# Layer 0's value parts in place, and the first output norm's sums on GpSimd, in a four-layer graph network

## The diff under test

Layer 0's values stay where they are, and the high half of each float32 (every second bfloat16 element) is the high part; the remainder is written to a second float32 area, and its high halves are the middle part. The four ScalarE copies per graph and their semaphores go; the area of values has one slot more, and the heads' results are written one slot further down. GpSimd squares `region`, adds the 8 tiles up (4, 2, 1) and adds the graph to a running tile `bnacc` of 128 columns; TensorE sums columns once, in the tail. Small tail buffers move into a tile of the late stream. The second product of the tail for `K2` stands inside the last output product. The orders of all engines are new.

```diff
-        early.vf = sb("early_vf", [P, VF + VF * 3 // 2], F32)
+        VF, VS = NT * H * 2 * E, NT * (H + 1) * 2 * E
+        early.vf = sb("early_vf", [P, VS + VF + VF // 2], F32)
...
+        def upper(ap):
+            return ap.bitcast(BF16).rearrange("p (t n two) -> p t n two", t=NT, two=2)[:, :, :, 1]
+        values0, rest0 = early.vf[:, 0:VS], early.vf[:, VS:VS + VF]
+        slots0 = values0.rearrange("p (t h c) -> p t h c", t=NT, h=H + 1)
+        Vf0, S0 = slots0[:, :, 1:, :], slots0[:, :, 0:H, :]
+        R0 = rest0.rearrange("p (t h c) -> p t h c", t=NT, h=H)
+        hi0 = upper(values0).rearrange("p t (h c) -> p t h c", h=H + 1)[:, :, 1:, :]
+        mid0 = upper(rest0).rearrange("p t (h c) -> p t h c", h=H)
+        low0 = early.vf[:, VS + VF:].bitcast(BF16).rearrange("p (t h c) -> p t h c", t=NT, h=H)
+        V0 = (hi0, mid0, low0)
...
             def cut1(g, k):          # VectorE
-                wait(early, g, "v_hi", k + 1)
-                nc.vector.tensor_tensor(Vf0[:, :, :, c], Vf0[:, :, :, c], V0[:, :, :, 0, c], ALU.subtract)\
-                    .then_inc(early.S["v_rest"], 1)
+                link(nc.vector.tensor_tensor(R0[:, :, :, c], Vf0[:, :, :, c], hi0[:, :, :, c], ALU.subtract))
             def cut2(g, k):          # VectorE
-                wait(early, g, "v_mid", k + 1)
-                nc.vector.tensor_tensor(V0[:, :, :, 2, c], Vf0[:, :, :, c], V0[:, :, :, 1, c], ALU.subtract)\
+                nc.vector.tensor_tensor(low0[:, :, :, c], R0[:, :, :, c], mid0[:, :, :, c], ALU.subtract)\
                     .then_inc(early.S["v_ready"], 1)
...
             def mask(g, i):          # TensorE; head likewise with V0[q][:, j, h, :]
-                                                V0[:, j, :, q, E:2 * E], start=(j == 0 and q == 0),
+                                                V0[q][:, j, :, E:2 * E], start=(j == 0 and q == 0),
...
+            def gstat(g):            # GpSimd, in place of TensorE's and ScalarE's
+                wait(late, g, "region", 1)
+                nc.gpsimd.tensor_tensor(square, region, region, ALU.mult).then_inc(late.S["squares"], 1)
+                wait(late, g, "squares", 1)
+                for s, v in ((1, square), (0, region)):
+                    if s == 0:
+                        wait(late, g, "g_full", 1)
+                    k = 4 * (1 - s)
+                    for i, n in enumerate((4, 2, 1)):
+                        nc.gpsimd.tensor_tensor(v[:, 0:n, :], v[:, 0:n, :], v[:, n:2 * n, :], ALU.add)\
+                            .then_inc(late.S["folds"], 1)
+                        wait(late, g, "folds", k + i + 1)
+                    nc.gpsimd.tensor_tensor(bnacc[:, s, :], bnacc[:, s, :], v[:, 0, :], ALU.add)\
+                        .then_inc(late.S["folds"], 1)
+                    wait(late, g, "folds", k + 4)
...
             def greg(g):             # VectorE
-                nc.vector.tensor_tensor(square, region, region, ALU.mult).then_inc(late.S["region"], 1)
...
             def gout(g):             # ScalarE
+                wait(late, g, "folds", 4)
             def gend(g):             # VectorE
-                go(nc.vector.tensor_tensor(bnacc[:, :], bnacc[:, :], bn_g[:, :], ALU.add))
+                wait(late, g, "folds", 8)
...
             def gstat(g):            # TensorE: removed
-                for s, src in ((0, region), (1, square)):
-                    for t in range(NT):
-                        last = nc.tensor.matmul(o[:, s:s + 1], src[:, t, :], ones[:, 0:1], start=(t == 0),
-                                                stop=(t == NT - 1))
...
             def gout(g):             # TensorE
+                        if f and j == HT and g.off == B - 1:
+                            pe.wait_ge(t_scale, 1)
+                            nc.tensor.matmul(early.gen[0:PAIRS, 0, 0:F], tcol, K2s[:, :], start=True, stop=True)\
+                                .then_inc(t_petk, 1)
...
+                        for s in range(2):
+                            last = nc.tensor.matmul(early.mps[:, 0, s:s + 1], bnacc[:, s, :], ones[:, 0:1], start=True,
+                                                    stop=True)
+                        last.then_inc(t_stat, 1)
...
 # orders; TensorE around the late output product
-L gagg 6, L gagg 7, A tp 1 1, A proj 1, A bc 1, L gstat, L gq, A rows 1, A mean 1, L gout, C tr 0,
+L gagg 6, L gagg 7, L gq, A tp 1 1, A proj 1, A bc 1, L gout, A rows 1, C tr 0, A mean 1, A wt 1 0,
 # GpSimd
-L rng 2, A sel 0, ..., A sel 6, C a8 0, C a8 1, C a8 2, C a8 3, C a8 4, A rng 1, C a8 5, C a8 6, C a8 7, A sel 7, C rng 0
+L rng 2, A sel 0, ..., A sel 6, C a8 0, C a8 1, A rng 1, L gstat, C a8 2, C a8 3, C a8 4, A sel 7, C a8 5, C a8 6, C rng 0, C a8 7
```

More of the change, by code:

```diff
@@ L28 @@
 EARLY = dict(ln_var=1, ln_log=1, rstd=1, nmr=1, h_ready=2, res_h=1, gen_full=27, gen_free=27, mean_lhs=2, f2_range=2,
-             f2_gmax=2, args=2, exps=3, v_full=2, v_hi=2, v_rest=2, v_mid=2, v_ready=4, bcast=8, act_cmp=8, mplus=16,
+             f2_gmax=2, args=2, exps=3, v_ready=4, bcast=8, act_cmp=8, mplus=16,
              slot_full=26, act_slot=26, weights=8, tile_done=7, mneg=4, eexp=4, xc_ready=2)
-LATE = dict(ln_var=3, ln_log=3, rstd=3, nmr=3, h_ready=6, gen_full=37, gen_free=37, mean_lhs=1, f2_range=2, f2_gmax=2,
+LATE = dict(ln_var=3, ln_log=3, rstd=3, nmr=3, h_ready=6, gen_full=36, gen_free=36, mean_lhs=1, f2_range=2, f2_gmax=2,
             args=2, exps=4, v_ready=4, weights=16, tile_done=14, mneg=2, eexp=2,
-            g_full=1, g_hi=2, g_rest=2, g_mid=2, g_ready=2, x3_ready=1, region=1)
+            g_full=1, g_hi=2, g_rest=2, g_mid=2, g_ready=2, x3_ready=1, region=1, squares=1, folds=8)
 PREP = dict(adj_conv=8, at_full=8, at_ready=8, a8_done=8, deg_ready=1)
-CHAIN_FIRST, CHAIN_TURN = 172, 444
+CHAIN_FIRST, CHAIN_TURN = 175, 446
 class Graph:
@@ L57 @@
 L wt 2 1, L wt 2 2, L wt 2 3, A mask 5, A mask 6, A mask 7, A head 0 0, A head 0 1, A head 1 0,
-A head 1 1, A head 2 0, L tp 3, A head 2 1, A head 3 0, L proj 3, L bc 3, A head 3 1, L wt 3 0, L wt 3 1,
-L wt 3 2, L wt 3 3, A head 4 0, A head 4 1, A head 5 0, A head 5 1, A head 6 0, L tp 4, A head 6 1,
-L gproj, A head 7 0, A head 7 1, L gagg 0, L gagg 1, L gagg 2, A tp 1 0, L gagg 3, L gagg 4, L gagg 5,
-L gagg 6, L gagg 7, A tp 1 1, A proj 1, A bc 1, L gstat, L gq, A rows 1, A mean 1, L gout, C tr 0,
@@ L62 @@
-A wt 1 0, A wt 1 1, C tr 1, A wt 1 2, C tr 2, A wt 1 3, C tr 3, C tp 0, C tr 4, C proj 0, C rows 0,
-C tr 5, C mean 0, C tr 6, C tr 7
+A head 1 1, A head 2 0, L tp 3, A head 2 1, L proj 3, A head 3 0, L bc 3, A head 3 1, L wt 3 0, L wt 3 1,
+L wt 3 2, L wt 3 3, A head 4 0, A head 4 1, A head 5 0, A head 5 1, A head 6 0, L tp 4, L gproj,
+A head 6 1, A head 7 0, A head 7 1, L gagg 0, L gagg 1, L gagg 2, L gagg 3, A tp 1 0, L gagg 4, L gagg 5,
+L gagg 6, L gagg 7, L gq, A tp 1 1, A proj 1, A bc 1, L gout, A rows 1, C tr 0, A mean 1, A wt 1 0,
@@ L64 @@
+A wt 1 1, C tr 1, A wt 1 2, C tr 2, A wt 1 3, C tp 0, C tr 3, C proj 0, C tr 4, C rows 0, C tr 5, C tr 6,
+C tr 7, C mean 0
 """,
     act="""
[L66 to L74, removed]
@@ L75 @@
-L gstat, L gq, C ln 0 1, L gout, C tr 0, C tr 1, C lin 0, C tr 2, A mean 1, A out1 1, C tr 3, C tp 0,
-A post3 1 0, C proj 0, A post3 1 1, C tr 4, C rows 0, C arg 0, C tr 5, C tr 6, C cut1 0, C tr 7,
-C mean 0
+A sel 0, L ln 2 0, A mask 0, L ln 2 1, C conv 0, L lin 2, A mask 1, L tp 2, A mask 2, C conv 1, L proj 2,
+L rows 2, L arg 2, L mean 2, A sel 1, A mask 3, A mask 4, C conv 2, C conv 3, L out1 2, A mask 5,
+L post3 2 0, A mask 6, L post3 2 1, L ln 3 0, A mask 7, L ln 3 1, A head 0 0, A head 0 1, A sel 2,
@@ new lines @@
+A head 1 0, L lin 3, A head 1 1, A sel 3, A head 2 0, L tp 3, A sel 4, L proj 3, A head 2 1, L arg 3,
+A head 3 0, A head 3 1, A sel 5, L out1 3, A head 4 0, L post3 3 0, A sel 6, L post3 3 1, A head 4 1,
+L ln 4 0, L ln 4 1, A head 5 0, C conv 4, L lin 4, L tp 4, A sel 7, A head 5 1, L gproj, A head 6 0,
+L gcut1 0, A head 6 1, L gcut2 0, C conv 5, A comb3 0, A head 7 0, A head 7 1, C conv 6, L gagg 0,
+L gagg 1, L gagg 2, L gagg 3, A tp 1 0, L gagg 4, C conv 7, L gagg 5, A comb3 1, L gagg 6, L gagg 7,
@@ L78 @@
+A tp 1 1, C ln 0 0, L gcut1 1, A proj 1, L gcut2 1, A rows 1, A arg 1, L gq, L gout, C ln 0 1, A mean 1,
+C tr 0, C tr 1, C lin 0, C tr 2, A out1 1, C tp 0, C tr 3, C proj 0, A post3 1 0, C tr 4, A post3 1 1,
+C rows 0, C arg 0, C tr 5, C tr 6, C tr 7, C mean 0
 """,
     dve="""
-A cut2 0, L ln 2 0, L ln 2 1, A val 0 1, L lin 2, A sel 0, L rows 2, A cut1 1, L rng 2, L arg 2, L val 2,
+A cut2 0, L ln 2 0, A val 0 1, L ln 2 1, L lin 2, A sel 0, A cut1 1, L rows 2, L rng 2, L arg 2, L val 2,
 L wt 2 0, L wt 2 1, A cut2 1, L wt 2 2, L wt 2 3, A sel 1, L post2 2 0, L post2 2 1, L post3 2 0,
@@ L83 @@
 L wt 3 1, L wt 3 2, L wt 3 3, A sel 5, L post2 3 0, L post2 3 1, L post3 3 0, L post3 3 1, L ln 4 0,
-L ln 4 1, A sel 6, L lin 4, A sel 7, A comb1 0, A comb2 0, L gcut1 0, A comb3 0, L gcut2 0, A comb1 1,
```

(72 more changed lines are left out.)

3 lines of the change are left out of this document (removed).

## The program it belongs to

```python
h = relu(layernorm(x)); x = x + L0(h, adj)   # 8-head attention, then 1-head attention
h = relu(layernorm(x)); x = x + L1(h, adj)   # 1-head attention, elu
h = relu(layernorm(x)); x = x + L2(h, adj)   # 1-head attention
h = relu(layernorm(x)); x = x + L3(h, adj)
# L3: w = row softmax of the transposed 0/1 adjacency (a mean over the neighbours)
region = matmul(w, features)
region = matmul(region, kernel_1) + bias_1
region = batch_norm(region, gamma_1, beta_1)      # mean and variance over all graphs and nodes
people = matmul(w.T, region)
people = matmul(people, kernel_2) + bias_2
people = batch_norm(people, gamma_2, beta_2)
```

## Where the time went without the edit

| | before |
|---|---|
| time, median of 3 runs | 1856.38 us (1854.93 to 1861.3) |
| profiled execution: own time, span | 1856.12 us, 1854.2 us |
| TensorE matmul busy | 1531.4 us, 83% |
| TensorE weight load busy | 1314.8 us, 71% |
| VectorE busy | 1413.7 us, 76% |
| ScalarE busy | 917.7 us, 49% |
| GpSimd busy | 198.1 us, 11% |
| mean granted TensorE clock | 0.92 of full speed |
| chain that ended last | PE 50%, DVE 30%, issue 12%, ACT 6% |

### One profiled run, no edit

The page is one execution under the profiler, slowest core; times in us unless marked ns, Lnnn a source line. Parts: engine busy times, 40 slices in busy tenths (PEclk is TensorE's granted clock), DMA queues, the critical chain, the costliest instruction groups (busy, mean ns, idle before and its releaser), DMA issues.

```text
span 1854.2 us, 51868 instructions
## 1 busy us (share of the span) xinstructions
PE 1531.4 (83%) x21620; PEld 1314.8 (71%) x21620; DVE 1413.7 (76%) x2535; ACT 917.7 (49%) x1788; POOL 198.1 (11%) x171
## 2 busy tenths in 40 slices
PE   1695699897989699897989799897989799884677
PEld 1495579874987579874987579874987589864553
DVE  3587799957998589968998589957998589955324
ACT  4553645547554645647554645637554645522314
POOL 2020111021002010021002010021002011000000
PEclk9897899998999899998999899998999999997778
DMA  5001000200011100210011100200001000004003
GB/s 163 24 26 36 12 24 3 71 35 18 9 37 36 36 24 3 71 35 23 4 37 36 36 24 3 71 35 12 14 26 46 12 1 2 3 12 147 1 4 91
DMA packets 45777, 60.40 MB, mean 33 GB/s; under 512 B 4577, under 2 KB 34529, under 8 KB 45537
## 3 DMA queue, kind: packets, MB, share of 16 engines
q1 hardware_dynamic: 45536, 56.98, 10.2%
HBM read 45.81 MB, written 11.01 MB: 31 GB/s over the span
## 4 chain that ended last, share of the span: by engine, by line
PE 50%; DVE 30%; issue 12%; ACT 6%; DMA 1%; SPq 0%; POOL 0%; DVEq 0%; POOLq 0%; ACTq 0%
PE early_mps L1220 12%; PE late_gen L1255 8%; PE early_mps L1203 7%; PE early_mps L1255 5%; PE late_gen L1313 4%; DVE early_m L924 4%; PE early_gen L1167 4%; DVE late_ring L943 3%; DVE early_m L931 2%; PE late_gen L1291 2%; PE early_gen L1255 2%; DVE xres L1017 1%; DVE early_hn L952 1%; DVE early_vf L913 1%; PE late_gen L1155 1%
## 5 line engine op out<-in xcount | busy, mean ns | idle before, releaser
L1220 PE MATMUL early_mps<-early_vf,early_m 128*128 128x66 bf16 x12288 | 407.3, 195 | 42.2 <-ACT early_vf L628 26.3
L1220 PEld LDWEIGHTS early_mps<-early_vf,early_m 128*128 128x128 fp8e4 x12288 | 403.1, 99 | 49.7 <-issue 48.9
L1203 PE MATMUL early_mps<-early_vf,ADJ 128*128 128x264 bf16 x1536 | 203.7, 294 | 79.3 <-DVE early_vf L913 74.7
L1255 PE MATMUL late_gen<-late_hn,late_ring 128*128 128x129 f32 x2048 | 232.8, 276 | 24.0 <-DVE late_ring L943 24.0
L1255 PEld LDWEIGHTS late_gen<-late_hn,late_ring 128*128 128x128 f32 x2048 | 229.9, 192 | 27.9 <-DVE late_ring L943 18.2
L924 DVE TENSOR_SCALAR early_m<-early_fb,early_nf 128x1024 fp8e4<-128x1024 f32 x320 | 236.8, 807 | 15.7 <-issue 9.5
L1203 PEld LDWEIGHTS early_mps<-early_vf,ADJ 128*128 128x128 fp8e4 x1536 | 153.3, 101 | 124.9 <-issue 83.2
L614 ACT ACTIVATE early_m<-early_fb,early_bigf 128x1024 uint8<-128x1024 f32 x192 | 206.2, 1140 | 30.2 <-PE early_mps L1220 26.5
L943 DVE SCALAR_TENSOR_TENSOR late_ring<-late_ht,late_fac,ADJ 128x1024 f32<-128x1024 f32 x128 | 155.7, 1275 | 3.2 <-PE late_gen L1255 3.2
L931 DVE TENSOR_TENSOR early_m<-early_m,ADJ 128x1024 uint32<-128x1024 uint32 x128 | 151.8, 1228 | 2.3
L465 POOL PARTITION_BROADCAST early_fb<-early_rows x64 | 90.2, 1410 | 480.7 <-DVE early_m L931 467.8
(11 more groups left out here) (241 smaller groups left out, 2302.0 us busy)
## 6 DMA issues: line engine op xcount, KB each, us to landing
adj_in<-in_adj SPq DMA_DIRECT2D x64, 512.0 KB, 3.9
xres<-in_x SPq DMA_DIRECT2D x8, 512.0 KB, 4.5
gt_dram<-late_hn SPq DMA_DIRECT2D x7, 512.0 KB, 3.3
early_vf<-gt_dram SPq DMA_DIRECT2D x14, 256.0 KB, 4.8
x_dram<-xres SPq DMA_DIRECT2D x6, 512.0 KB, 5.5
ADJ<-x_dram SPq DMA_DIRECT2D x6, 512.0 KB, 8.0
out<-ADJ SPq DMA_DIRECT2D x12, 256.0 KB, 3.4
out<-xres SPq DMA_DIRECT2D x4, 256.0 KB, 3.7
```

The costliest lines, as they stand in the source:

```text
L1203: last = nc.tensor.matmul(early.mps[:, i % 2, 0:H * E], AT[:, g.par, j, i * P:(i + 1) * P], V0[:, j, :, q, E:2 * E], start=(j == 0 and q = ...
L1220: last = nc.tensor.matmul(early.mps[:, k % 2, i * 2 * E:(i + 1) * 2 * E], early.M[:, h % 2, j, (HT * f + i) * P:(HT * f + i + 1) * P], V0[ ...
L1255: last = nc.tensor.matmul(banks[b][:, c:c + E1], tile[:, i * P:(i + 1) * P], st.V1[:, j, :], start=(j == 0 and i == tiles[0]), stop=(j == ...
```

## Measured

The kernel now needs 0.85% less time.

| | before | after |
|---|---|---|
| time, median | 1857.49 us (4 runs, 1854.93 to 1861.3) | 1843.34 us (4 runs, 1841.79 to 1843.53) |
| ratio of after to before | | 0.9915 (95% interval 0.990 to 0.993) |
| span of the profiled execution | 1854.2 us | 1839.7 us |

The kernel became 0.85% faster, 14 us, where 41 us were forecast. The first fence is the page of the changed kernel: busy time and share of each engine, then two of its costliest groups, which answer to the earlier trace rows.

A forecast was written before the change was run, and what follows sets the result against it. The prediction took one chain alternating between engines, not any engine's total, as the bound. Savings of 27, 18 and 5 us less 8 us left 42 us, of which it took 41: 1815 us, range 1794 to 1844 us.

The forecast's parts named there:

- What bounds the kernel: Around the change, one chain that alternates between engines; TensorE idles 74.7 us over 8 graphs before the masked matmuls.
- Value parts in place: Before the masked matmuls, dropping ScalarE's copies shortens TensorE's wait by 3.4 us per graph, 27 us for 8 graphs.
- Sums off TensorE: Ahead of the large output product, TensorE's column sums go: 18 us for seven graphs, about 5 us for the last.
- The bound of 2.5 us: Per graph, from VectorE finishing the last split part (801.3 us) to the output product's start (803.8 us).
- GpSimd's new work beside VectorE: About 3,000 more elements per partition per graph while VectorE makes split parts: a loss of 1 us per graph, 8 us.
- New orders: The changed orders of the engines were taken to add nothing to the time.
- The way to a slower kernel: Head and mask matmuls, 611 us busy, stream every second bf16 element; 10% longer would give near 1876 us.

## Review

### Why the prediction had the direction right and the size wrong

The main cause of the outcome: the change gives GpSimd tensor_tensor operations in every graph, between operations over partitions, and GpSimd reloads its code wherever it turns from one kind to the other. In the loop that is twice per graph, each time with a pair of MODIFY_POOL_CONFIG instructions. The second reload began only when the input of layer 0's maximum over partitions was ready, and this maximum stands in the chain that the kernel waits for: the maximum, the factors, the values, their parts, the masked matmuls. VectorE waited 36.3 us for it, against 5.9 us before. With the reload moved to an idle stretch of GpSimd, by one small operation, the changed kernel takes 1804.3 instead of 1843.3 us. So the reload costs 39 us, while the rest of the change is worth 53.6 us (1857.9 minus 1804.3). The kernel before with nothing but one column of tensor_tensor per graph takes 1900.5 us, 43 us more.

That the measured 1843.3 us lies inside the forecast range of 1794 to 1844 us is luck: no reload was in the forecast, and its 39 us were offset by savings that were forecast too small.

The Trainium skill states in GPSIMD Engine Reference, section 2.1 Instruction dispatch, that the first call to freshly loaded code pays about 6 us behind the `MODIFY_POOL_CONFIG`, without an instruction in the profile to show for it. The traces agree for the operations over partitions (5.6 to 6.3 us from the MODIFY_POOL_CONFIG pair to their start) and show somewhat more for tensor_tensor (6.7 to 7.8 us).

Point by point:

- What bounds the kernel: one chain across the engines, not any engine's total. Right. TensorE's idle time ahead of the masked matmuls fell by 30 us, and its matmuls were busy 30 us less, yet the kernel gained 14 us; TensorE's wait for ScalarE's copies of the transposed adjacency rose from 32.4 to 62.5 us, because those steps stand behind ScalarE's exponentials, which wait for the delayed maximum (38.8 us with the reload hidden).
- Value parts in place, forecast 27 us from a shorter wait before the masked matmuls. The mechanism was right and the size wrong: with this part alone the kernel took 1842.8 us, 15 us less. The wait became 20 us shorter, not 27. The forecast had mixed 4.9 us for one graph and 2.9 us for the next into 3.4 us per graph. In the first of these, VectorE stood idle for 2.84 us where its loop turned back, and ScalarE's second copy ended inside this idle time, so removing the copy saved nothing there: that graph gained 2.0 us. Such graphs are two of eight; the others gained 2.5 to 2.7 us each. Then TensorE's masked matmuls were busy 9 us more, which the forecast held at nothing, as the last point says.
- Sums off TensorE, forecast 2.5 us in seven graphs and 5 us in the last, 23 us in all. The direction was right; the size was too small. With the new orders and the sums on TensorE the kernel took 1836.4 us, and with the sums on GpSimd and the reload hidden 1804.3 us, 32 us less. The bound of 2.5 us took the end of VectorE's last split as fixed. It comes 26.0 us behind the head matmuls before, 25.1 us with the new orders, and 24.3 us with the sums on GpSimd too (averages of six graphs). Between the last two of these kernels the stretch from the head matmuls to the output product went from 28.6 to 24.8 us per graph, the full 3.7 us of the sums. The forecast also left out what came behind the sums: with them, the granted clock was 0.50 for 3 to 6 us at the start of the output product in six of eight graphs, and the product was busy 96.3 us in all; without them the clock was 1.00 there in seven of eight graphs, and the product took 85.8 us. In the last graph, the stretch from the head matmuls to the output product went from 180.5 to 172.5 us. The share of the square that VectorE no longer makes was not tried apart.
- GpSimd's new work beside VectorE, forecast 8 us. This is the step that failed: GpSimd was priced by the elements that it works on and by their contention with VectorE, and the reloads were not in it. They cost 39 us on the chain. GpSimd is busy 83 us more. VectorE's steps that make the weights of the second attention, which run beside it, were busy 80.0 us before, 88.0 us with the new orders and 95.2 us in the changed kernel, and TensorE's wait for them rose from 2.4 to 5.0 us. That contention is the reason, and what it costs in time, was not tried apart.
- New orders, forecast nothing. They gained about 6 us (1842.8 against 1836.4 us, with intervals that touch).
- The way to a slower kernel, 10% more for the head and masked matmuls because TensorE reads every second element (61 us), came about in small part. With the value parts in place alone, the masked matmuls were busy 212.9 us against 203.7 us, 4.5% more, and the head matmuls 406.2 against 407.3 us. That the head matmuls fell to 394.8 us in the changed kernel is not speed: 89 of them ran at a granted clock of 0.50, where 557 did before. The Trainium skill, in SBUF — State Buffer, Door 1: The DMA port swizzle, says that consecutive accesses to the same 16-byte line run at full bandwidth, and that each access that crosses to a new line pays a penalty. Every second bfloat16 still puts four elements in a line but crosses to a new line twice as often. The head matmuls agree with the first half (192.7 ns at a full clock in both kernels), the masked ones do not run as fast as before (281 and 288 ns); whether the crossings are the reason was not tried, and weight loads of the same busy time stand beside the head matmuls and may hide a cost there.

The sum in the end, in us: value parts 15 less, orders 6 less, sums 32 less, reload 39 more, together 14 less. Each term is the difference of two neighbouring kernels, so the sum comes out by construction; how terms act on each other is inside them.

### What to carry to other kernels

Before a new kind of operation goes to GpSimd, look at which kinds it already runs: two kinds in turns reload its code, at 5.5 to 7.8 us each time in these runs. Look also at when the reload begins: in front of the maxima it began when their input was ready, in front of the last square 55 us before its input came. In the program the square's wait stands directly ahead of it, and another semaphore step lies between the maximum and its wait; whether that decides was not tried. Where the mix is wanted, a small operation of the needed kind, put where GpSimd is idle, takes the reload off the path. And where a distance in a timeline is to shrink by what is removed from it, its idle pieces have to be added up by their releasers first: an "issue" gap is no part of what goes away, and a step that ends inside such a gap is off the path already.

### What the hardware showed that was not expected

- A change of code shows in the profile neither as busy time nor as a wait for a named engine: GpSimd's idle time before it is put down to "issue" (16.41 us in one graph, of which 5.6 us were the reload). Its signs are MODIFY_POOL_CONFIG at the operation's line, and an operation that starts over 5 us after its input while its engine is idle. The pair alone is not enough: one at 1.5 us, in the kernel's setup, had its operation 0.1 us behind it.
- The kernel before pays such a reload too, but only in front of its first maximum, at 53.6 us, and once ahead of its tail. The 8 casts per graph ran between the operations over partitions without one.
- One tensor_tensor of 128x1 per graph cost 43 us in a kernel of 1857.9 us.
- A reload also costs clock: of the 39 us, 12 us were longer matmuls, with the granted clock at 0.50 for 57 us more.
- Column sums of one column each, ahead of a large product, were followed by a granted clock of 0.50 in the product: 9 of its matmuls in 3 us instead of 16.
